# Reordering VectorE's work in a two-attention and expert kernel: tail, row statistics and the two ends

## The diff under test

In cross-attention, the tail of tile n-1 (residual sum, layer norm) moves from the end of step n-1 on VectorE to step n, behind the low part of tile n's probabilities. In self-attention, the statistics of a group's rows (mean and mean of squares) leave the chain that ends in the scale factors and are made in the odd step before; the rows are loaded a step earlier for that, and the last two passes are written out in the programs of VectorE and SyncE. At the start of self-attention the rotations are interleaved with V's low part and the scaling of the keys. At its end the split of the expert weights, the first chunk's statistics and the router's weights take other places.

```diff
-SCALE_LINKS = 3 + RSQRT_LINKS
+STAT_LINKS = 4
+SCALE_LINKS = STAT_LINKS + RSQRT_LINKS
# SyncE, attention_pass
-                    if t % GT == 0:
+                    if t % GT == 0 and ph == CROSS:
                         load_rows(ph, g + 2, t // GT)
-                        if ph == CROSS:
-                            load_ctx(g + 2, t // GT)
-                            load_res(ph, g + 1, (t // GT + 1) % 2)
+                        load_ctx(g + 2, t // GT)
+                        load_res(ph, g + 1, (t // GT + 1) % 2)
+                    if t % GT and ph == SELF:
+                        load_rows(ph, g + 3, (t // GT + 1) % 2)
# ScalarE, self_step
-                if final and n == TILES - GT:
-                    split_experts()
-                if final and n == TILES - 1:
-                    rows_full(0, 0)
+                    split_experts(1)
...
                 u_high(ph, n, 1, t)
+                if final and n == TILES - 1:
+                    rows_full(0, 0)
...
+                if final and n == TILES - GT - 1:
+                    split_experts(0)
# VectorE
-            def scales(g, slot, uses, there=True):
+            def row_statistics(g, slot, uses):
+                ch = Chain(dve, att[SELF]["scales"], g, SCALE_LINKS)
+                dve.wait_ge(att[SELF][f"x_in{slot}"], 16 * uses)
+                statistics(ch, [xin[:, slot, i, :] for i in range(GT)])
+                mean_squares(ch, GT, rs_v[:, 3 * GT:4 * GT])
+            def scales(g, slot, there=True):
...
+                if there:
+                    ch.k = STAT_LINKS
                 if before_:
                     dve.wait_ge(s["squares_ps"], g)
-                    ins = ts(rs_v[:, 0:n], b_misc[:]..., 0.0, RMS_EPS, ALU.max, ALU.add)
-                    if not there:
-                        ch.link(ins)
-                if there:
-                    dve.wait_ge(s[f"x_in{slot}"], 16 * uses)
-                    statistics(ch, [xin[:, slot, i, :] for i in range(GT)])
-                    mean_squares(ch, GT, rs_v[:, n:n + GT])
+                    ch.link(ts(rs_v[:, 0:n], b_misc[:]..., 0.0, RMS_EPS, ALU.max, ALU.add))
# VectorE, cross_step
                 probs_low(ph, n)
+                if type(n) is not int or n > 0:
+                    tail(n - 1, (t - 1) % STEPS, it - (1 if t == 0 else 0))
                 u_low(ph, n, 0, t)
...
-                tail_norm(tail_sum(ph, n, t, it), t, it)
# VectorE, self_step
                 if last:
                     expert_lows(1)
-                    router_weights()
+                if type(n) is int and n == TILES - GT:
+                    chunk_rms(first_chunk.pop())
...
-                    scales(ready + 1, 1 - slot, it + 2, is_there(ready + 1, GROUPS))
+                    scales(ready + 1, 1 - slot, is_there(ready + 1, GROUPS))
                     v_low(ready, slot)
+                if t % 2 and is_there(next_ + 1, GROUPS):
+                    row_statistics(next_ + 1, slot, it + 2 + t // GT)
+                if type(n) is int and n == TILES - GT - 1:
+                    first_chunk.append(chunk_statistics(0, 0, 1))
+                    router_weights()
+                if type(n) is int and n == TILES - GT:
+                    expert_lows(0)
                 if not last:
                     tail_sum(ph, n, t, it)
...
-                if type(n) is int and n == TILES - GT - 1:
-                    chunk_rms(chunk_statistics(0, 0, 1))
-                if type(n) is int and n == TILES - GT:
-                    expert_lows(0)
# VectorE, self_attention, before the steps
+                row_statistics(1, 1, 1)
                 h_times_gram(0)
...
                 turn(0, 0, 0, range(2))
-                scales(1, 1, 1)
+                scales(1, 1)
+                turn(0, 0, 0, range(2, 3))
                 v_low(0, 0)
+                turn(0, 0, 0, range(3, 4))
                 k_scale(0, 0)
-                turn(0, 0, 0, range(2, ROTS))
+                turn(0, 0, 0, range(4, ROTS))
...
+                row_statistics(2, 0, 2)
-                all_steps(self_step)
+                all_steps(self_step, 2)
```

More of the change, by code:

```diff
@@ L447, in all_passes @@
             def all_passes(ph):
+                written_out = 1 if ph == CROSS else 2
                 attention_pass(ph, 0)
-                with sp.Fori(1, PASSES - 1) as it:
+                with sp.Fori(1, PASSES - written_out) as it:
                     attention_pass(ph, it)
-                attention_pass(ph, PASSES - 1, last=True)
+                for it in range(PASSES - written_out, PASSES):
+                    attention_pass(ph, it, last=it == PASSES - 1)
                 if ph == SELF:
@@ L499, in _ @@
             load_res(SELF, 0, 0)
+            load_rows(SELF, 2, 0)
             for m in range(ROTS):
@@ L1127, in u_high, with split_experts @@
                          value_bank(ph, half, b, t, n)[:].rearrange("p (h c) -> p h c", h=NPAIR)).then_inc(s["u_hi"], 1)
[L1129 to L1134, removed]
+            def split_experts(a):
+                name, dst, src = (("wg", W_g, q_flat[0][:, 0:2048]), ("wu", W_u, q_flat[0][:, 2048:4096]))[a]
+                act.wait_ge(w_in[name], 32)
+                src = src.rearrange("p (k c) -> p k c", k=KD)
+                for k in range(KD):
+                    copy(dst[:, 0, k, :], src[:, k, :], scale=ln_w[:, 1, k:k + 1]).then_inc(pr["hi_e"], 1)
             def chunk_scale(c, u):
@@ L1401, in norm_group @@
                 ch.last(last)
-            def scales(g, slot, uses, there=True):
+            def row_statistics(g, slot, uses):
[3 more added lines that the diff above has]
+                mean_squares(ch, GT, rs_v[:, 3 * GT:4 * GT])
+                assert ch.k == STAT_LINKS
+            def scales(g, slot, there=True):
                 s = att[SELF]
@@ L1410, in scales @@
                 before_ = type(g) is not int or g > 0
+                if there:
+                    ch.k = STAT_LINKS
                 if before_:
                     dve.wait_ge(s["squares_ps"], g)
-                    ins = ts(rs_v[:, 0:n], b_misc[:].rearrange("p (n c) -> p n c", c=S)[:, 0:n, 0], 0.0, RMS_EPS,
-                             ALU.max, ALU.add)
-                    if not there:
-                        ch.link(ins)
-                if there:
-                    dve.wait_ge(s[f"x_in{slot}"], 16 * uses)
-                    statistics(ch, [xin[:, slot, i, :] for i in range(GT)])
-                    mean_squares(ch, GT, rs_v[:, n:n + GT])
-                cols = slice(0 if before_ else n, n + GT if there else n)
-                rsqrt(ch, None, *(a[:, cols] for a in (rs_v, rs_t, rs_y)), cols.stop - cols.start)
+                    ch.link(ts(rs_v[:, 0:n], b_misc[:].rearrange("p (n c) -> p n c", c=S)[:, 0:n, 0], 0.0, RMS_EPS,
+                               ALU.max, ALU.add))
+                else:
+                    ch.link(nc.vector.memset(rs_v[:, 0:n], 1.0))
+                rsqrt(ch, None, rs_v, rs_t, rs_y, n + GT if there else n)
                 r = rs_y[:].bitcast(F32)
@@ L1569, in read_keys, with k_scale @@
                     last.then_inc(s["k_pass_ev"], 1)
-            def k_scale(g, slot, halves=range(2)):
+            def k_scale(g, slot):
                 s = att[SELF]
@@ L1574, in k_scale @@
                 dve.wait_ge(s["rotated"], CLEARS + ROTS * g + 1)
-                for r in halves:
+                for r in range(2):
                     rows = slice(r * RD, (r + 1) * RD)
@@ L1578, in k_scale @@
                     last = tt(v, v, b_misc[rows, GTOK:2 * GTOK].unsqueeze(1).to_broadcast([RD, 2 * KPAIR, GTOK]), ALU.mult)
-                    if r == 1:
-                        last.then_inc(s["k_scaled"], 1)
+                last.then_inc(s["k_scaled"], 1)
             def v_low(g, gslot):
@@ L1602, in cross_step, with tail @@
                     norm_group(ready + 1, t // GT % 2, it + 2)
-                tail_norm(tail_sum(ph, n, t, it), t, it)
+            def tail(n, t, it):
+                tail_norm(tail_sum(CROSS, n, t, it), t, it)
             def self_step(it, t):
@@ L1640, in self_step, with all_steps @@
                         read_keys(next_, 1 - slot, j)
-                if type(n) is int and n == TILES - GT - 1:
-                    chunk_rms(chunk_statistics(0, 0, 1))
-                if type(n) is int and n == TILES - GT:
-                    expert_lows(0)
-            def all_steps(step):
+            first_chunk = []
+            def all_steps(step, written_out):
                 for t in range(STEPS):
                     step(0, t)
-                with dve.Fori(1, PASSES - 1) as it:
+                with dve.Fori(1, PASSES - written_out) as it:
                     for t in range(STEPS):
                         step(it, t)
-                for t in range(STEPS):
-                    step(PASSES - 1, t)
+                for it in range(PASSES - written_out, PASSES):
+                    for t in range(STEPS):
```

(7 more changed lines are left out.)

## The computation

```python
# 1 cross-attention, 16 heads of 128, context rows of 128
q, k, v = layernorm(x) @ Wq, ctx @ Wk, ctx @ Wv
x = x + softmax(q @ k.T / sqrt(128)) @ v @ Wo
# 2 self-attention on y = layernorm(x), 16 query heads, 4 key heads
h = rmsnorm(y) * ln1_w
q, k, v = rope(rmsnorm(h @ wq)), rope(rmsnorm(h @ wk)), h @ wv
x1 = y + softmax(causal(q @ k.T / sqrt(128))) @ v @ wo
# 3 experts, the best 2 of 8 for each row
t = rmsnorm(x1) * ln2_w
x = x + x1 + sum_e(combine[e] * ((silu(t @ wg[e]) * (t @ wu[e])) @ wd[e]))
```

## Where the time went without the edit

| | before |
|---|---|
| median of three runs | 1815.9 us |
| the profiled execution | 1819.98 us |
| its span | 1818.2 us |
| TensorE matmuls busy | 1678.3 us, 92% |
| VectorE busy | 1341.4 us, 74% |
| ScalarE busy | 789.1 us, 43% |
| GpSimd busy | 639.7 us, 35% |
| granted TensorE clock, mean | 0.971 |

### Its profile

The page is one execution under the profiler, slowest core; times in us unless marked ns, Lnnn a source line. Parts: engine busy times, 40 slices in busy tenths (PEclk is TensorE's granted clock), DMA queues, the critical chain, the costliest instruction groups (busy, mean ns, idle before and its releaser), DMA issues.

```text
span 1818.2 us, 34946 instructions
## 1 busy us (share of the span) xinstructions
PE 1678.3 (92%) x12005; PEld 1530.1 (84%) x12005; DVE 1341.4 (74%) x3002; ACT 789.1 (43%) x1636; POOL 639.7 (35%) x504
## 2 busy tenths in 40 slices
PE   6899999999999976999999999999999979999998
PEld 6888898888889766888898888888888868887887
DVE  4577777777777664777777777778877877877776
ACT  4444444444444342434444444344444444444443
POOL 0111111111111015444444444444444415655665
PEclk8999999999999887999999999999999989999999
DMA  5001001010110221111111111111111320111100
GB/s 170 16 27 39 27 26 40 26 38 26 32 34 22 77 87 41 39 47 41 45 41 46 41 40 46 39 42 38 46 46 40 77 86 27 36 52 54 35 13 24
DMA packets 102449, 80.41 MB, mean 44 GB/s; under 512 B 9696, under 2 KB 100964, under 8 KB 101860
## 3 DMA queue, kind: packets, MB, share of 16 engines
q1 hardware_dynamic: 102372, 79.42, 15.2%
HBM read 41.64 MB, written 16.78 MB: 32 GB/s over the span
## 4 chain that ended last, share of the span: by engine, by line
PE 67%; DVE 14%; issue 6%; DMA 4%; SPq 4%; POOL 4%; ACT 1%; DVEq 0%; POOLq 0%; ACTq 0%
PE b_proj L527 26%; PE b_out L527 16%; PE b_score L527 15%; PE b_pv L527 6%; SPq L416 3%; PE b_pv L754 2%; DMA mask_rot<-qT 2%; POOL keys L1837 2%; DVE keys L1550 1%; DMA mask_rot<-keys 1%; DVE rs_t L245 1%; DVE xn L1431 1%; DVE rs_v L1389 1%; PE b_misc L606 1%; POOL qT L1843 1%
## 5 line engine op out<-in xcount | busy, mean ns | idle before, releaser
L527 PE MATMUL b_proj<-hT,weights 128*128 128x256 f32 x3456 | 455.8, 291 | 24.4 <-DVE V L1342 23.9
L527 PEld LDWEIGHTS b_proj<-hT,weights 128*128 128x128 f32 x3456 | 438.1, 198 | 31.1 <-DVE V L1342 18.2
L527 PE MATMUL b_out<-weights,U 128*128 128x512 f32 (+1 forms) x2048 | 379.5, 343 | 4.4 <-ACT U L1006 4.4
L1820 POOL TENSOR_TENSOR prob<-prob,sm 128x512 f32<-128x512 f32 x128 | 137.5, 1094 | 651.8 <-DVE sm L1461 451.4
L527 PEld LDWEIGHTS b_out<-weights,U 128*128 128x128 f32 x2048 | 317.6, 191 | 48.3 <-ACT U L1006 5.3
L527 PE MATMUL b_score<-keys,qT 128*128 128x64 f32 (+1 forms) x2048 | 246.5, 280 | 0.0
L527 PEld LDWEIGHTS b_score<-keys,qT 128*128 128x128 f32 x2048 | 240.3, 196 | 7.1 <-issue 6.7
L1006 ACT ACTIVATE qT<-b_proj,norm_w 128x256 f32<-128x256 f32 x256 | 107.4, 471 | 208.3 <-PE b_proj L527 208.3
L1342 DVE TENSOR_TENSOR U<-b_pv,U 128x512 fp32r<-128x512 f32 x128 | 82.2, 683 | 119.2 <-ACT U L1006 119.2
L1006 ACT ACTIVATE qT<-b_proj 128x256 f32<-128x256 f32 x258 | 85.4, 383 | 190.7 <-PE b_proj L527 185.3
L1831 POOL TENSOR_TENSOR mask_rot<-mask_rot,sin_t 128x512 f32<-128x512 f32 x80 | 119.4, 1492 | 79.3 <-DMA mask_rot<-qT 57.6
(11 more groups left out here) (176 smaller groups left out, 2706.0 us busy)
## 6 DMA issues: line engine op xcount, KB each, us to landing
mask_rot<-qT SPq DMA_DIRECT2D x256, 64.0 KB, 2.0
xin<-in_x_dram SPq DMA_DIRECT2D x16, 256.0 KB, 2.8
res<-in_x_dram SPq DMA_DIRECT2D x16, 256.0 KB, 2.8
x_scratch<-summed SPq DMA_DIRECT2D x32, 128.0 KB, 1.8
y_scratch<-ln_out SPq DMA_DIRECT2D x32, 128.0 KB, 1.9
xin<-y_scratch SPq DMA_DIRECT2D x16, 256.0 KB, 2.7
res<-y_scratch SPq DMA_DIRECT2D x16, 256.0 KB, 2.8
mask_rot<-keys SPq DMA_DIRECT2D x64, 64.0 KB, 2.0
```

The costliest lines, as they stand in the source:

```text
L527: return nc.tensor.matmul(dst, lhsT, rhs, start=start, stop=stop, skip_group_check=True)
L1820: tt(p, p, sm[:, t % 2, b, :].unsqueeze(2).to_broadcast([P, NPAIR, S]), ALU.mult).then_inc(s["probs"], 1)
```

## Measured

New time over old: 0.957, so faster.

The kernel after takes 1742.2 us (median of 4 runs, 1741.1 to 1745.7), against 1823.9 us for four runs of the kernel before at that time. The ratio of the means is 0.957, with a 95% interval from 0.951 to 0.964: faster; it leaves out one disturbed run of before (1860.2 us).

What follows compares the result with a forecast made beforehand. The prediction took TensorE, busy in 92% of the span, to bound the kernel and added up removable waits: 16 + 32 + 3 = 51 us, from 1815.9 to 1765 us, range 1742 to 1798.

Steps and rivals of the forecast that it cites:

- The tail, 16 us forecast: Cross-attention: moving the tail removes TensorE's recurring wait before the probability-value products, 18.5 us in 14 waits; 16 us counted.
- The row statistics, 32 us forecast: Self-attention: waits for scale factors (22.8 us) and V's low part (23.9 us) shrink; two thirds of 46.7 us counted, 32.
- The two ends of self-attention, 3 us forecast: Start and end of self-attention: reordering there taken at 3 us, an estimate.
- The strongest way to slower: Tail delays U's low part; TensorE waits about 1.5 us before 32 cross-attention output projections, self-attention gives nothing: 1864 us.

## Looking back

### Why the prediction was right, and which of its terms was mis-sized

The forecast was 1765 us, faster, with a range from 1742 to 1798. The direction and the cause were right. That 1742.2 us still lies in the range is luck: it is 0.2 us inside, and the fastest of the four runs (1741.1 us) is outside. The measured outcome has one cause, and it was named: TensorE bounds the kernel, and the new order of VectorE takes away waits of TensorE, with slower matmuls that stood behind them. It came in three parts that add up. Against 1816.4 us, the tail moved alone took 1791.0 us, the row statistics moved alone 1783.7 us, the two ends of self-attention reordered alone 1798.9 us: 25.4 + 32.7 + 17.6 = 75.7 us, and all together 1816.4 - 1742.2 = 74.2 us. No part carries most of it. Each of the three is known to 5 or 6 us. The forecasts for them were 16, 32 and 3 us (two thirds of 46.7 us, which the 32 was to be, are 31). So of the 23 us that were missing, some 15 are the two ends and some 9 the tail.

Point by point:

- The tail, 16 us forecast from the wait ahead of the probability-value products, which the profile puts down to "issue" but which stands where VectorE still works on the tail before it makes the low part of the probabilities. The loop of tiles 1 to 30 lost 17.8 us, the whole of TensorE's idle time there. U's low part came later, as said, and nothing waited for it. The other 8 us of the tail's 25.4 lie at least in part in the last two tiles of cross-attention, which the sum left out: with the tail alone they took 37.7 us, against 41.1 to 46.2 us in three profiles with the old order there.
- The row statistics, 32 us forecast: two thirds of the waits for the scale factors and for V's low part, because GpSimd would hold up the inverse root's links in place of the statistics'. The total came out, the way to it did not, and that is luck too. The two waits fell from 46.7 to 26.0 us, by less than half and not by two thirds. The hold-up is as foretold, and larger: four links are held, up to 1.22 us each, where three were, so that the chain became only 0.6 us shorter per group. Another 1.0 us per group came from a step that the prediction did not look at: the scaling of the rows behind the chain took 1.62 us beside a GpSimd instruction before, and now runs just ahead of it in 0.61 us. A good part of the rest is matmul time: 8.7 of the 29.7 us that the loop lost in the full change. With two GpSimd instructions narrowed to an eighth of their columns, so that most of one bank's sine part was left out, two of the held links fell from 1.22 and 1.15 us to 0.25 and 0.18 us, and the loop lost another 26.8 us (the kernel took 1713.4 us in one run).
- The two ends of self-attention, 3 us forecast: this is the term that was mis-sized most. Reordered alone they gave 17.6 us. The start went from 64.0 to 55.1 us (the first scores had waited 8.88 us for a rotation that stood behind the keys' scaling on VectorE, and then waited 1.37) and the last two tiles from 36.1 to 27.4 us (the probability-value products had waited 5.56 us behind the first chunk's statistics, and then 1.62). Both waits stood in the trace of before. In a rolled loop a wait is found by its count; at an end each occurs once, and it has to be looked up one at a time.
- What no term of the sum held is the clock. Of the 78.9 us between the two profiled executions 22.4 are the same matmuls in less time. The clean case is the last two tiles of cross-attention. With the old order TensorE waits there 4.5 and 4.7 us, and the products behind the first wait took 1.65 us in all three profiles of that order, against 0.96 us with the wait filled by matmuls of no use and VectorE's order unchanged. With the old order the granted clock of this stretch was 0.70 to 0.83 (a mix of the two levels, 1.2 and 2.4 GHz) and the stretch took 41.1 to 46.2 us; filled, the wait was as long, the clock 1.00, and the stretch took 36.5 us (the kernel 1808.6 us, with waits of self-attention filled too). So the slower matmuls cost 4.6 to 9.7 us there, beside about 9 us of the two waits. In the self-attention loop of before the waits of 1.4 + 1.4 us cost 1.5 us more in about every second group (50.0 in place of 48.5 us); with filled waits as with shortened ones these groups vanished but for one near the loop's start. How much of the 22.4 us belongs to the waits and how much to the swing of the clock from execution to execution is not settled. The Trainium skill's page "TensorE: Matmul & The Clock Gate", section "HAM oscillation — how this bites in real kernels", tells of waits behind which the next matmuls start at the lower clock; the trace agrees (1.65 against 0.96 us).

The strongest way to slower, a tail that holds up U's low part and with it the output projection, did not come in the loop: TensorE is busy for all of its 521.9 us. It came once, at the last cross-attention tile, where the output projection waits 3.67 us and then takes 8.64 in place of 5.8 us. There is time left at that end: with the old order and filled waits it takes 36.5 us, with the new order 39.0 us.

The loop of self-attention gives 29.7 us in the full change and 24.1 us with the statistics alone. Of the 5.6 us between them 3.6 lie in the loop's last odd step and belong to the ends: with the statistics alone TensorE waits 3.78 us there for the scale factors, in the full change 1.40 us, and with the ends alone 1.31 us. The other 2 us are spread over the groups, and no run took them apart.

### What to carry to other kernels

When one engine is nearly full, sum up its waits by stretch, and look at each stage's first and last tiles one at a time: the two ends of self-attention held as much gain here (17.6 us) as the whole loop of cross-attention (17.8 us). Price a wait of TensorE at its own length plus the slower matmuls behind it; the granted clock of the stretch says whether there are any, and more than one profile is needed to say how many. Before moving work off a chain of short VectorE links, look at what GpSimd runs beside the place where the remaining links will land.

### What the runs showed of the hardware

Behind waits of only 1.4 + 1.4 us, 0.7 us apart, the projections took 7.5 in place of 6.0 us in about half of the groups of before, and 8.5 to 8.7 us in five groups in a row of another profile with the same waits. Over the runs the order with the longer waits also scattered more: 1810.2 to 1829.2 us in 19 runs before, 1741.1 to 1745.7 us in four after.

A VectorE instruction on 128 x 8 numbers that takes 0.17 us alone takes up to 1.22 us beside a GpSimd instruction on 128 x 512, and ends with it; about two links get through for each GpSimd instruction. The Trainium skill's page "SBUF — State Buffer", section "Who interferes with whom", says that a VectorE instruction with two inputs in SBUF contends with a GpSimd instruction that reads SBUF, and its section "Summary: rules for kernel authors" that the second one to issue blocks fully until the first is done. The trace agrees: the link that took 1.22 us started 0.10 us behind the GpSimd instruction and ended 0.03 us behind its end, and with the GpSimd instruction narrowed from 1.29 to 0.32 us the link beside it took 0.25 us.
